# Key-value products of two tiles side by side in every second slot of a linear-attention and channel-mix layer

**Profiler page.** One profiled execution on the slowest core, in us unless ns is written; L12 is line 12 of the kernel. 1 busy time (PEld: TensorE's weight loads), 2 busy tenths in 40 slices (PEclk: granted clock), 3 DMA queues, 4 the chain that ended last, 5 costly groups with the idle time before them and its releaser, 6 DMA issues.

```text
span 358.1 us, 6463 instructions; the slowest of 8 cores (354.4 to 358.1 us)
## 1 busy us (share of the span) xinstructions
PE 344.4 (96%) x2167; PEld 283.1 (79%) x2167; DVE 270.4 (75%) x472; ACT 227.0 (63%) x463; POOL 174.0 (49%) x279
## 2 busy tenths in 40 slices
PE   6999999999999999999999999999999999989992
PEld 4787788788677888888768798898988989878872
DVE  2558766655689879876799999999999686574736
ACT  4775655557664656565679667666677675575741
POOL 2025754444406676557746259375484666133411
PEclk9899999999999999999999999999999999999998
DMA  7997111112202121127603233432543433332012
GB/s 168 319 292 220 31 30 32 31 29 59 60 1 60 45 75 42 48 66 137 211 3 61 57 64 89 101 90 73 117 90 89 104 69 93 88 82 68 32 40 77
DMA packets 54947, 30.84 MB, mean 86 GB/s; under 512 B 35585, under 2 KB 44417, under 8 KB 54914
## 3 DMA queue, kind: packets, MB, share of 16 engines
q1 hardware_dynamic: 54770, 30.29, 32.6%
q10 hardware_dynamic: 144, 0.13, 0.1%
HBM read 22.03 MB, written 8.39 MB: 85 GB/s over the span
## 4 chain that ended last, share of the span: by engine, by line
PE 43%; DVE 26%; issue 9%; DMA 7%; SPq 6%; ACT 4%; POOL 4%; DVEq 0%; POOLq 0%; ACTq 0%
DVE area L1096 4%; PE psum_k L411 4%; PE psum_k L414 4%; PE psum_k L413 4%; DMA y_mid<-y_blocks 4%; PE psum_v L411 4%; PE psum_q L411 4%; PE psum_q L414 4%; PE psum_q L413 4%; DVE stats L1064 4%; PE psum_v L413 3%; PE psum_v L414 3%; SPq L333 3%; DVE q_prod L1028 2%; DVE area_r L1108 2%
## 5 line engine op out<-in xcount | busy, mean ns | idle before, releaser
L1287 POOL TENSOR_TENSOR area<-area 128x256 f32<-128x256 f32 x32 | 24.2, 775 | 49.9 <-DVE area L998 49.9
L1344 POOL TENSOR_SCALAR var_eps<-mean_var 128x1 f32<-128x1 f32 x31 | 11.4, 368 | 66.5 <-DVE mean_var L1066 65.7
L411 PE MATMUL psum_q<-wa_hi,key_hi 128*128 128x256 f32 x128 | 36.9, 288 | 2.0 <-DVE wa_lo L1103 2.0
L411 PE MATMUL psum_v<-wa_hi,area_r 128*128 128x512 f32 (+1 forms) x92 | 36.9, 401 | 0.0
L414 PE MATMUL psum_q<-wa_hi,key_lo 128*128 128x256 f32 x128 | 36.2, 283 | 0.0
L413 PE MATMUL psum_q<-wa_lo,key_hi 128*128 128x256 f32 x128 | 36.2, 283 | 0.0
L413 PE MATMUL psum_v<-wa_lo,area_r 128*128 128x512 f32 (+1 forms) x92 | 35.5, 386 | 0.0
L414 PE MATMUL psum_v<-wa_hi,area_r 128*128 128x512 f32 (+1 forms) x92 | 35.4, 385 | 0.0
L1381 POOL TENSOR_TENSOR wa_lo<-area,wa_hi 128x512 fp32r<-128x512 f32 x16 | 23.1, 1463 | 19.9 <-ACT wa_hi L779 19.9
L1287 POOL TENSOR_TENSOR q_ring<-area 128x256 f32<-128x256 f32 x32 | 23.9, 767 | 15.7 <-DVE area L998 15.7
L767 ACT ACTIVATE area<-area,mu_rest 128x256 f32<-128x256 f32 x56 | 24.5, 500 | 10.4 <-DMA area<-y_mid 10.4
(11 more groups left out here) (188 smaller groups left out, 1036.1 us busy)
## 6 DMA issues: line engine op xcount, KB each, us to landing
area<-x_T SPq DMA_DIRECT2D x16, 256.0 KB, 2.7
x_res<-x SPq DMA_DIRECT2D x16, 256.0 KB, 3.3
y_mid<-y_blocks SPq DMA_DIRECT2D x64, 64.0 KB
area<-y_mid SPq DMA_DIRECT2D x64, 64.0 KB, 2.9
out<-area SPq DMA_DIRECT2D x15, 256.0 KB, 2.9
y<-w_kqv SPq DMA_DIRECT2D x8, 256.0 KB, 7.0
y<-w_ffn SPq DMA_DIRECT2D x6, 256.0 KB, 9.3
q_ring<-w_kqv SPq DMA_DIRECT2D x4, 256.0 KB, 8.3
```

The lines of the kernel that those rows point to most:

```text
L411: nc.tensor.matmul(psum, lhs_hi(c), rhs_hi(c), start=(c == 0 and not onto), stop=False, skip_group_check=onto)
L1287: last = nc.gpsimd.tensor_tensor(parts[0][:, :, side], parts[1][:, :, side], parts[2][:, :, 1 - side], ALU.add)
L1344: nc.gpsimd.tensor_scalar(var_eps[:, place, n:n + 1], mean_var[:, place, n, 1:2], LN_EPS, None, ALU.add).then_inc(eps_added, 1)
```

**Timings so far.**

- time, median of 3 runs: 357.76 us (357.65 to 358.16)
- the profiled execution's own time: 359.95 us
- its span, first to last instruction, slowest core (core 5): 358.1 us
- spans of the 8 cores: 354.4 to 358.1 us
- granted TensorE clock of that core, mean: 0.992
- TensorE matmul busy: 344.4 us, 96% of the span
- TensorE weight load busy: 283.1 us, 79%
- VectorE busy: 270.4 us, 75%
- ScalarE busy: 227.0 us, 63%
- GpSimd busy: 174.0 us, 49%
- chain that ended last, by engine: PE 43%; DVE 26%; issue 9%; DMA 7%; SPq 6%; ACT 4%; POOL 4%

**Reference program.**

```python
qkv = x @ Wqkv.T + bqkv
q, k, v = split(qkv);  q = rmsnorm(q, gq);  k = rmsnorm(k, gk)
qf, kf = relu(rope(q)), relu(rope(k))                  # by head
vpad = concat([v, 1], axis=-1)                         # 33 columns per head
vk  = einsum('bhlp,bhld->bhpd', vpad, kf)              # sum over the 1024 tokens of a sequence
res = einsum('bhpd,bhld->bhlp', vk, qf)
attn = res[..., :-1] / (res[..., -1:] + 1e-6)
x = layernorm(x + rmsnorm(attn @ Wout.T + bout, gout))
x = layernorm(x + channel_mix(x, W_r, W_k, W_v, mu_r, mu_k))
```

**Modification.** Key features get two buffers, values three. In the even slots 2 to 14 TensorE makes `kv_product(s - 2)` and `kv_product(s - 1)` one behind the other, where before one stood (after the query product, and the transposes from slot 10 on). The odd slots 3 to 13 have none. Slot 15 keeps its two where they were. `k_features` and `v_take` wait for the product one tile earlier than before. `v_ext` grows and moves to the end of the area, where it overlaps the staging tiles of `val`, so SyncE issues the loads of `val` at the head of slot 16 and waits for the last kv product first. All else stays.

```diff
-        qkv_words = 2 * KC * P + KC * BT + 5 * D + 6 * D + 2 * HEADS * EW + TB * 3 * HF + D
+        qkv_words = 2 * KC * P + KC * BT + 5 * D + 7 * D + 3 * HEADS * EW + TB * 3 * HF + D
...
-        k_rot, k_feat = cut([P, D]), cut([P, D])
+        k_rot, k_feat = cut([P, D]), cut([P, 2, D])
...
-        v_ext = cut([P, 2, HEADS, EW])
         cos_t = cut([P, TB, HF])
         sin_t = cut([P, TB, DH])
+        v_ext = cut([P, 3, HEADS, EW])
...
+                if s == MIX_START:
+
+                    sp.wait_ge(t_kv, TILES)
+                    for c in range(KC):
+                        sp.dma_start(val_stage[c], mix_weights(2, c)).then_inc(val_in, 16)
                 n = attn_tile(s)
...
-                    for c in range(KC):
-                        sp.dma_start(val_stage[c], mix_weights(2, c)).then_inc(val_in, 16)
...
-                            kv_cols[g * DH:(g + 1) * DH, c, :], k_feat[:, h * DH:(h + 1) * DH],
-                            v_ext[:, s % 2, h, :], start=(t == 0 and c == 0), stop=(t == TB - 1),
+                            kv_cols[g * DH:(g + 1) * DH, c, :], k_feat[:, s % 2, h * DH:(h + 1) * DH],
+                            v_ext[:, s % 3, h, :], start=(t == 0 and c == 0), stop=(t == TB - 1),
...
+            def kv_pair(s):
+
+                if s % 2 == 0:
+                    kv_product(s - 2)
+                    kv_product(s - 1)
...
             for s in range(2, MIX_START):
                 n = attn_tile(s)
                 k_product(s)
-                if s == 2:
-                    kv_product(0)
+                if s < TB + 1:
                     q_product(s)
-                    v_product(s)
-                    kv_product(1)
-                elif s < TB + 1:
-                    q_product(s)
-                    kv_product(s - 1)
+                    kv_pair(s)
                     v_product(s)
                 elif s == TB + 1:
...
                     fold_product(0)
-                    kv_product(s - 1)
                     q_transposes(n)
                     v_product(s)
                     o_product(n)
                 elif s < LAST:
                     q_product(s)
                     q_transposes(n)
-                    kv_product(s - 1)
+                    kv_pair(s)
                     v_product(s)
                     o_product(n)
...
-                need(act, t_kv, s - 1)
-                nc.scalar.activation(v_ext[:, s % 2, :, 0:DH], by_head(v_bank[s][:, :]), ACT.Copy).then_inc(a_v, 1)
+                need(act, t_kv, s - 2)
+                nc.scalar.activation(v_ext[:, s % 3, :, 0:DH], by_head(v_bank[s][:, :]), ACT.Copy).then_inc(a_v, 1)
...
-                need(act, t_kv, s)
-                nc.scalar.activation(k_feat[:, :], k_rot[:, :], ACT.Relu, scale=rms[:, s, SK:SK + 1]).then_inc(a_kf, 1)
+                need(act, t_kv, s - 1)
+                nc.scalar.activation(k_feat[:, s % 2], k_rot[:, :], ACT.Relu, scale=rms[:, s, SK:SK + 1]).then_inc(a_kf, 1)
```

**After the run.** The edit hardly moved the run time (-0.25%).

Over 13 runs each, side by side, the changed kernel took 357.0 us (356.62 to 357.41) and the kernel before 357.93 us. The ratio is **0.9975**, 95% interval 0.9966 to 0.9983, so 0.9 us less (0.6 to 1.2), where 1.15 less was forecast. One run of either kernel in which half a chip ran at a lower clock is left out.

What follows compares the result with a forecast made beforehand. TensorE was taken to bound the first stage, its savings reaching the second whole. Terms +0.40 - 0.95 + 0 + 0.03 - 0.63 = -1.15 us took the median 357.76 to 356.6 us, range 356.0 to 358.0.

Steps and rivals of the forecast that it cites:

- Slot 2: Pair 0/1: product 1 waits for tile 1's key features, delaying slot 3's second key matmul; +0.40 us.
- One kv product: TensorE, read in slot 8: a lone kv product costs 0.59 us, 0.26 of it work, the rest entering and leaving.
- c: Cost of a second kv product directly behind the first on TensorE: taken as 0.275 us, between 0.26 and 0.59.
- Slot 9: Loses kv_product(8) but gains 0: o_product(0) still waits for q_low, so TensorE waits 0.6 us longer.
- slot 10: Gains a second product, which covers a 0.25 us wait for q_low; c - 0.25 = +0.03 us.
- Slots 11 to 14: Pairs 10/11 and 12/13 save 0.315 us each, -0.63 in all; odd slots keep 0.36 of cover.
- The val loads: Val weights issued after kv_product(15) land by 184, with 5 us of room before ScalarE reads them; 0.
- B: Each kv product keeps its own 0.12 us end, so c = 0.40, sum -0.40, time 357.4; chance 0.15.
- C: First stage shortens but the hand-over at kv_product(15) in slot 15 gives it back; -0.1 us, 357.7; chance 0.15.
- D: Second product costs a whole one, its wait stopping weight prefetch; c = 0.59, +0.74 us, 358.5; chance 0.10.

Runs made afterwards that it cites:

- val_late: Kernel before with only the four val loads issued at the head of slot 16, behind the last kv product's wait; ratio 0.9998 (0.9989 to 1.0007).
- one_update: Changed kernel with only the second product of each pair updating the semaphore, by two; even slots stay 9.12 us (slot 8 9.05).
- twice_adjacent: Kernel before with each kv product of slots 3 to 8 issued twice, copies side by side; slots of 9.08 and 9.12 us.
- twice_apart: Kernel before with each kv product of slots 3 to 8 issued twice, second copy behind the value product; slots of 9.39 and 9.40 us.

**Why the prediction came out as it did.**

The forecast was 356.6, with the changed kernel at 357.0 and the ratio at 0.9975 instead of 0.9968. Direction and place of the parts held; the size was a sixth too large (1.15 against 0.98 in the first stage). One term was clearly mis-sized, and a smaller error the other way hid a part of it.

*Slot 2* (+0.40 forecast, +0.38 measured). The stall was readable from before: an input whose end doesn't move (GpSimd's root mean square ends it, not TensorE), against a consumer moved ahead of it. The semaphore took 0.05 (31.92 to 31.97), not 0.08.

*One kv product* (0.59 forecast, 0.615 measured in slots 3 to 7, 0.59 in slots 11 and 13). I added up to the second matmul behind it and no further. The slot lengths, 8.775 with and 8.16 without, hold 0.025 more, in the ten matmuls behind. That all 16 products look alike holds for their records and the 0.12 behind them; ahead of them are 0.32 behind a matmul of 512 columns and 0.20 behind a transpose.

*c, the mis-sized term* (0.275 forecast; measured 0.34 in slots 4 and 6, 0.27 in slot 8, 0.32 in slots 12 and 14). I took the records of the second product to run like those of the first and nothing else to change. The run is longer by 0.305 instead, and the matmuls behind it take 0.035 more (slots 4 and 6) to 0.03 less (slot 8) than behind a lone product. Two pairs saved 0.27, one 0.34 and two 0.27, where 0.315 was forecast for each. The step of the prediction that failed is "I take c = 0.275"; its range (0.26 to 0.59) held the value. With the measured c's in the forecast's own sum the first stage is 0.90 shorter. The measured 0.98 is nearer the forecast because the products of slots 3, 5 and 7 gave 0.07 more than 0.59 each, which I had not foreseen: that much of the fit is luck.

*Slot 9* (0) and *slot 10* (+0.03 forecast, +0.06 measured). The wait of slot 9 grew to 0.83 where 0.9 was said, and its chain was the one named: moving `q_high` and `q_low` up took it away.

*Slots 11 to 14* (-0.63 forecast, -0.54 measured). The odd slots lost 0.59 each (11.93 to 11.35, rounded), as forecast, and had 0.37 of cover left; the rest is c again.

*The val loads* (0). val_late shows 0.9998.

*Rivals.* B is refuted by one_update, and by twice_adjacent, whose first copy has no update either. By its size alone the result would not have told it from the forecast: -0.98 lies between -1.15 and B's -0.40. C, the hand-over: on core 5 the last key features ended at 172.87 and `kv_product(15)` started at 172.92, 0.33 behind the last query matmul where 0.32 is usual, so nearly without a wait and without slack. On some cores the wait is there, and not by the change: `kv_product(15)` was held by 0.4 to 1.1 us on three cores in the first profile of before and by 0.4 on one in the second, after the change by no more than 0.11 on any. With a ratio that agrees with the first stage (0.9 us and 0.98) there is no sign that the gain was given back. D is refuted by the changed kernel itself and by twice_adjacent: the second product carries its two waits, and its first record comes 0.015 behind the last of the first product. A second product costs a whole one only when it stands alone, as in twice_apart.

The rule that the Trainium skill gives in TensorEngine Tiling (Array Packing), section Key Properties, that a change of mode drains and a change of tile doesn't, fits this: 0.318 ahead of the first record, behind a matmul of 512 columns, and 0.127 behind the last, the same for runs of 32, 64 and 128 records. The tail that the Trainium skill gives in TensorE: Matmul & The Clock Gate, section The cost: per-tile semaphore tail, is 126 ns for 16 tiles and one update. The prediction set it beside the 0.12 at the end of a run, but these products are 16 matmuls on four tiles, for which that section's formula makes some 70 ns, an estimate. So the likeness of the two figures shows nothing, and no time went with an update inside a run.

**What to carry to other kernels.**

Where TensorE changes between full and tiled matmuls, count the changes and not the matmuls: here a lone product of 16 tiny matmuls costs 0.615 us and one more directly behind it 0.27 to 0.34. Before moving a product, ask of each place two things: does its last input come from an engine that the move doesn't shift (slot 2), and did the moved work cover a wait that ends on another engine (slot 9); here the first turned a saving into a loss of 0.38, the second hid the whole saving of one pair. Each could be undone by order alone, for 0.72 and 1.01 us, where the change itself gave 0.99.

**What the runs showed that I had not expected.**

- A run of small tiled matmuls is not at one rate: 0.263 us from first to last for 32 records and some 0.30 for each 32 more up to 128, with short breaks in it.
- Behind such a run ordinary matmuls can be slow for a while: ten of them took from nothing to 0.06 us more in all, and not by the length of the run.
- The change from fp32r to fp32 at full width cost nothing over the pitch, the change to 32 columns 0.09 us, with a change of precision and without.
- Two profiled executions of one program, on TensorE's path equal within 0.01 us over 139 us, differ by 1.24 us behind it, most of it from 136 us on. A smaller difference of spans between two single profiles says nothing.
- Taking the wait off slot 9 also took off the wait of slot 10 in the kernel before (12.23 to 11.94), one slot behind the edit.
